# Second feed-forward only for the chosen token-expert pairs, in blocks of 128 slots

**Profile.** How to read it: one execution, slowest core, us unless ns; L and a number is a source line. 1 busy time by engine, 2 the same in 40 slices (tenths; PEclk the granted TensorE clock), 3 DMA queues, 4 the chain that set the end, 5 groups by cost and what they waited for, 6 DMA issues and landing times.

```text
span 334.0 us, 6265 instructions; the slowest of 8 cores (327.7 to 334.0 us)
## 1 busy us (share of the span) xinstructions
PE 278.6 (83%) x1960; PEld 212.7 (64%) x1960; DVE 216.9 (65%) x577; ACT 173.2 (52%) x422; POOL 76.6 (23%) x70
## 2 busy tenths in 40 slices
PE   2796785859989495958977959999899999999995
PEld 2531362636547284644756836767598989999995
DVE  0537458476965568767898776656993477656554
ACT  2366655924796642435587583356663243333331
POOL 1232026373665143433333330200000010000000
PEclk9998797797999969769899997999999999999999
DMA  7997000000000000000000000000000000000000
GB/s 194 302 325 246 1 0 2 0 0 3 1 1 2 0 1 3 0 0 3 0 2 2 2 0 2 1 2 0 1 2 2 2 1 33 0 2 1 3 0 33
DMA packets 2080, 9.81 MB, mean 29 GB/s; under 512 B 240, under 2 KB 384, under 8 KB 1536
## 3 DMA queue, kind: packets, MB, share of 16 engines
q1 hardware_dynamic: 2048, 9.41, 8.8%
HBM read 8.88 MB, written 0.52 MB: 28 GB/s over the span
## 4 chain that ended last, share of the span: by engine, by line
PE 65%; DVE 17%; issue 7%; ACT 4%; DMA 2%; POOL 2%; DVEq 1%; SPq 0%; ACTq 0%; POOLq 0%
PE ps L659 17%; PE ps L448 8%; PE ps L574 7%; PE ps L450 6%; PE ps L449 6%; PE ps L483 4%; DVE x L975 4%; PE ps L508 2%; DMA pt<-vo 2%; PE ps L622 2%; PE ps L526 2%; PE ps L602 2%; PE ps L498 2%; DVE work L962 2%; PE ps L611 1%
## 5 line engine op out<-in xcount | busy, mean ns | idle before, releaser
L768 ACT ACTIVATE work<-ps 128x512 f32<-128x512 f32 x64 | 38.5, 602 | 66.4 <-PE ps L450 64.7
L659 PEld LDWEIGHTS ps<-w_sb,work 128*128 128x128 f32 x512 | 65.1, 191 | 9.0 <-issue 4.9
L659 PE MATMUL ps<-w_sb,work 128*128 128x128 f32 x512 | 67.6, 277 | 2.3 <-DVE x_in L994 2.3
L983 DVE SCALAR_TENSOR_TENSOR work<-work,ps 128x512 f32<-128x512 f32 x64 | 42.5, 681 | 22.0 <-ACT work L768 21.9
L1047 POOL TENSOR_TENSOR work<-work 128x512 f32<-128x512 f32 x32 | 40.6, 1274 | 58.9 <-ACT work L756 58.8
L574 PEld LDWEIGHTS ps<-w,work 128*128 128x128 f32 x256 | 35.4, 208 | 13.9 <-issue 12.1
L574 PE MATMUL ps<-w,work 128*128 128x128 f32 x256 | 38.3, 297 | 6.3 <-POOL work L1047 4.7
L975 DVE SCALAR_TENSOR_TENSOR x<-ps,r,x 128x128 f32<-128x128 f32 x128 | 35.9, 342 | 6.6 <-PE ps L574 5.6
L753 ACT ACTIVATE work<-work 128x512 f32<-128x512 f32 x32 | 20.2, 632 | 35.5 <-DVE work L962 35.4
L1021 POOL TENSOR_TENSOR rs<-vv,minus_half 128x4 f32<-128x4 f32 (+1 forms) x8 | 9.4, 1175 | 112.0 <-DVE vv L838 104.6
L448 PE MATMUL ps<-in_lo,w_hi 128*128 128x512 f32 x48 | 25.1, 522 | 8.1 <-DVE x L975 4.5
(11 more groups left out here) (135 smaller groups left out, 471.6 us busy)
## 6 DMA issues: line engine op xcount, KB each, us to landing
work<-w SPq DMA_DIRECT2D x1, 2048.0 KB, 16.5
w_sb<-w SPq DMA_DIRECT2D x1, 2048.0 KB, 24.8
work<-w10T SPq DMA_DIRECT2D x1, 1024.0 KB, 11.0
w<-w20T SPq DMA_DIRECT2D x1, 1024.0 KB, 19.5
ex<-qk SPq DMA_DIRECT2D x1, 512.0 KB, 3.4
ctx_t<-ctxT SPq DMA_DIRECT2D x2, 256.0 KB, 8.1
x_in<-x SPq DMA_DIRECT2D x2, 256.0 KB, 9.1
pt<-vo SPq DMA_DIRECT2D x1, 512.0 KB, 7.7
```

The lines of the kernel that those rows point to most:

```text
L659: mm = pe.matmul(BANK[yb][:, P * s:P * s + P], s1[:, j % 4, P * s:P * s + P], w21_sb[:, j, :], start=(c == 0 and s == 0), stop=(c == C1 - ...
L768: act.activation(th1[:, j % 2, :], BANK[b], ACT.Tanh, scale=0.5).then_inc(th1_ready[t], 1)
L983: dve.scalar_tensor_tensor(out=s1[:, j % 4, :], in0=th1[:, j % 2, :], scalar=1.0, in1=BANK[hb], op0=ALU.add, op1=ALU.mult).then_inc(free[h ...
```

**Timings so far.**

- time, median of 3 runs: 336.0 us (333.37 to 336.83)
- span of the profiled execution, slowest core: 334.0 us (cores 327.7 to 334.0)
- busy: TensorE matmul (PE) / its weight loads (PEld): 278.6 us (83%) / 212.7 us (64%)
- busy: VectorE (DVE) / ScalarE (ACT) / GpSimd (POOL): 216.9 (65%) / 173.2 (52%) / 76.6 us (23%)
- DMA: 9.81 MB, nearly all in the first tenth of the span
- the chain of waits, by engine: PE 65%, DVE 17%, issue 7%, ACT 4%, DMA 2%, POOL 2%

**Reference program.**

```python
x = x + _L0_xattn_ref(_layernorm(x), ctx_1024, ...)   # attention, 8 heads
x = x + _L0_ffn_ref(_layernorm(x), ...)               # 16 experts, 4 chosen
x = x + _L1_xattn_ref(_layernorm(x), ctx_1024, ...)   # attention, 16 heads
x = x + _L1_ffn_ref(_layernorm(x), ...)               # 8 experts, 2 chosen: the layer that changes

def _L1_ffn_ref(x, choice, W1, W2):                   # W1 (8, 128, 512), W2 (8, 512, 128)
    weights = jax.nn.softmax(jnp.einsum('bsd,ed->bse', x, choice), axis=-1)
    k_w, k_idx = jax.lax.top_k(weights, 2)
    cw = jnp.sum(jax.nn.one_hot(k_idx, 8) * k_w[..., None], axis=-2)
    for e in range(8):
        h = jax.nn.silu(xt @ W1[e]) @ W2[e]
        y = y + cwt[:, e:e + 1] * h
    return y
```

**Modification.** Each token has two chosen experts, so a tile has 1,024 token-expert pairs. Each pair gets a slot: its rank among the pairs of its expert (matmuls with a triangle of ones) plus the start of the expert, rounded up to 128. That takes at most 15 blocks of 128 slots. Eight indirect DMAs scatter the tokens to slots in DRAM, four plain ones read them back; each group of four blocks is transposed on TensorE (turn). Each block belongs to one expert, and its weights, 128 x 1,024 values (512 KB), are fetched from DRAM by an indirect DMA into a ring of six. h1 and y1 of a block are four matmuls of 128 x 128 x 128 each, in plain float32, no longer in split precision. Results go to DRAM (put); eight indirect DMAs gather each token's two rows (get), and acc1 weighs and adds them. The preparation of the second layer's weights goes; at the start they are joined into one DRAM table, and the slots are zeroed. BEHIND is a new string.

All indirect DMAs are issued by GpSimd, which also serves the layer norms (ln_stats) and the first feed-forward (s0), in the order of the list. The diff, cut to its core:

```diff
+BLOCKS = (TILE * K1 - P) // P + E1
+SLOTS = BLOCKS * P
+PER_EXPERT = TILE // P
+GROUP = 4
+GROUPS = -(-BLOCKS // GROUP)
+RING = 6
...
-            ("route_a", 1), ("route_b", 1), ("route_c", 1)]
+            ("route_a", 1), ("route_b", 1), ("rank", 0), ("place", 0), ("scatter", 0), ("route_c", 1), ("share", 0)]
...
+    steps = [("fetch", b) for b in range(RING)] + [("turn", 0)]
+    for b in range(BLOCKS + 2):
+        if b < BLOCKS:
+            steps += [("h1", b)]
+        if 0 <= b - 1 < BLOCKS:
+            steps += [("s1", b - 1)]
+        if 0 <= b - 2:
+            steps += [("y1", b - 2)]
+            if b - 2 + RING < BLOCKS:
+                steps += [("fetch", b - 2 + RING)]
+            if (b - 2) % GROUP == GROUP - 1 or b - 2 == BLOCKS - 1:
+                steps += [("put", (b - 2) // GROUP)]
+        if b % GROUP == 1 and b // GROUP + 1 < GROUPS:
+            steps += [("turn", b // GROUP + 1)]
+    return steps + [("get", s) for s in range(SUBS)] + [("acc1", s) for s in range(SUBS)] + [("store", 0)]
...
-        w11_hi = sb("w11_hi", [P, E1 * C1, P], F32R)
-        w11_lo = sb("w11_lo", [P, E1 * C1, P], F32R)
-        w21_sb = sb("w21_sb", [P, E1 * C1, D])
+        w12_at = sb("w12_at", [P, RING, 2 * F1])
...
+            sp.dma_start(w12[:, 0:F1], w11.rearrange("p e f -> (p e) f")).then_inc(joined, 16)
+            sp.dma_start(w12[:, F1:2 * F1].rearrange("(p e) n -> p e n", e=E1),
+                         w21.rearrange("p (e c) d -> p e (c d)", c=C1)).then_inc(joined, 16)
+            sp.wait_ge(consts, 1)
+            for t in range(TILES):
+                sp.dma_start(slots_in[t].rearrange("(b p) d -> p b d", p=P),
+                             zeros[:, :].unsqueeze(1).to_broadcast([P, BLOCKS, D])).then_inc(zeroed, 16)
 
             for name, j, t in SCHEDULE:
-                if name == "store":
-
-                    wait_emptied(sp, banks_of("y1", E1 * C1 - 1, t)[0], "y1", E1 * C1 - 1, t)
+                if name == "scatter":
+
+                    sp.wait_ge(scattered[t], 16 * SUBS * K1)
+                    for g in range(GROUPS):
+                        n = min(GROUP, BLOCKS - GROUP * g)
+                        rows_in = slots_in[t][TILE * g:TILE * g + P * n, :].rearrange("(b p) d -> p b d", p=P)
+                        sp.dma_start(xb_group[t][g][:, 0:P * n].rearrange("p (b d) -> p b d", d=D),
+                                     rows_in).then_inc(block_loaded[t][g], 16)
+                elif name == "put":
+
+                    b = min(GROUP * j + GROUP, BLOCKS) - 1
+                    wait_emptied(sp, banks_of("y1", b, t)[0], "y1", b, t)
+                    rows_out = slots_out[t][TILE * j:P * b + P, :].rearrange("(b p) d -> p b d", p=P)
+                    sp.dma_start(rows_out, y_rows[t][:, TILE * j:P * b + P].rearrange("p (b d) -> p b d", d=D)
+                                 ).then_inc(put_done[t], 16)
+                elif name == "store":
+
+                    sp.wait_ge(acc_step[t], SUBS * K1)
                     sp.dma_start(out[t], acc[t][:, :, :]).then_inc(stored, 16)
...
+                elif name == "rank":
+
+                    pe.wait_ge(sel_ready[t], 1)
+                    wait_free(pe, b, name, j, t)
+                    picks = sel[t][:, :, :].rearrange("p s e -> p (s e)")
+                    pe.matmul(BANK[b][:, 0:SUBS * E1], earlier[:, :], picks, start=True, stop=False,
+                              skip_group_check=True)
+                    for s in range(SUBS):
+                        later = BANK[b][:, E1 * (s + 1):E1 * (SUBS + 1)].rearrange("p (s e) -> p s e", e=E1)
+                        mm = pe.matmul(later, ones[:, :],
+                                       sel[t][:, s, :].unsqueeze(1).to_broadcast([P, SUBS - s, E1]), start=False,
+                                       stop=(s == SUBS - 1), skip_group_check=True)
+                    mm.then_inc(full[b], 1)
+                elif name == "turn":
+                    pe.wait_ge(block_loaded[t][j], 16)
+                    wait_free(pe, b, name, j, t)
+                    for i in range(min(GROUP, BLOCKS - GROUP * j)):
+                        mm = pe.transpose(BANK[b][:, P * i:P * i + P], xb[t][GROUP * j + i], ident[:, :])
+                    mm.then_inc(full[b], 1)
                 elif name == "h1":
-                    if j == 0:
-                        pe.wait_ge(split_ready[t], 2)
-                        if t == 0:
-                            pe.wait_ge(w11_split, SUBS)
-                    wait_free(pe, b, name, j, t)
-                    mm3(BANK[b], w11_hi[:, j, :], w11_lo[:, j, :], in_hi[t][:, :],
-                        in_lo[t][:, :]).then_inc(full[b], 1)
+                    if j % GROUP == 0:
+                        wait_emptied(pe, banks_of("turn", j // GROUP, t)[0], "turn", j // GROUP, t)
+                    n = BLOCKS * t + j
+                    pe.wait_ge(fetched[n % RING], 16 * (n // RING + 1))
+                    wait_free(pe, b, name, j, t)
+                    for c in range(C1):
+                        mm = pe.matmul(BANK[b][:, P * c:P * c + P], w12_at[:, n % RING, P * c:P * c + P],
+                                       xT[t][:, P * j:P * j + P], start=True, stop=True, skip_group_check=True)
+                    mm.then_inc(full[b], 1)
                 elif name == "y1":
 
-                    c = j % C1
-                    hb, yb = banks_of("h1", j, t)[0], banks_of(name, j - c + C1 - 1, t)[0]
+                    hb, last = banks_of("h1", j, t)[0], last_of_group(j)
+                    yb = banks_of(name, last, t)[0]
                     wait_emptied(pe, hb, "h1", j, t)
-                    if c == 0:
-                        wait_free(pe, yb, name, j + C1 - 1, t)
-                    if t == 0 and j == 0:
-                        pe.wait_ge(prep_a, 4)
-                    for s in range(SUBS):
-                        mm = pe.matmul(BANK[yb][:, P * s:P * s + P], s1[:, j % 4, P * s:P * s + P], w21_sb[:, j, :],
-                                       start=(c == 0 and s == 0), stop=(c == C1 - 1), skip_group_check=True)
-                    if c == C1 - 1:
-                        mm.then_inc(full[yb], 1)
+                    if j % GROUP == 0:
+                        wait_free(pe, yb, name, last, t)
+                    n = BLOCKS * t + j
+                    for c in range(C1):
+                        mm = pe.matmul(BANK[yb][:, P * (j % GROUP):P * (j % GROUP) + P],
+                                       s1[:, j % 4, P * c:P * c + P], w12_at[:, n % RING, F1 + D * c:F1 + D * c + D],
+                                       start=(c == 0), stop=(c == C1 - 1), skip_group_check=True)
+                    mm.then_inc(full[yb] if j == last else y1_done, 1)
...
+                elif name == "place":
+
+                    wait_full(dve, 0, "rank", 0, t)
+                    got = BANK[0][:, 0:SUBS * E1].rearrange("p (s e) -> p s e", e=E1)
+                    counts = BANK[0][:, SUBS * E1:SUBS * E1 + E1]
+                    dve.tensor_tensor(over[t][:, :, :], counts.unsqueeze(2).to_broadcast([P, E1, PER_EXPERT]),
+                                      above[:, :].unsqueeze(1).to_broadcast([P, E1, PER_EXPERT]),
+                                      ALU.is_gt).then_inc(place_step[t], 1)
+                    dve.wait_ge(place_step[t], 1)
+                    flat = over[t][:, :, :].rearrange("p e k -> p (e k)")
+                    dve.tensor_tensor(summed[t][:, :, :], flat.unsqueeze(1).to_broadcast([P, E1, E1 * PER_EXPERT]),
+                                      before[:, :, :], ALU.mult).then_inc(place_step[t], 1)
+                    dve.wait_ge(place_step[t], 2)
+                    dve.tensor_reduce(base[t][:, :], summed[t][:, :, :], AX.X, ALU.add).then_inc(place_step[t], 1)
+                    dve.wait_ge(place_step[t], 3)
+                    dve.tensor_tensor(pos[t][:, :, :], got, base[t][:, :].unsqueeze(1).to_broadcast([P, SUBS, E1]),
+                                      ALU.add).then_inc(free[0], 1)
+                    wait_emptied(dve, 0, "rank", 0, t)
+                    dve.scalar_tensor_tensor(out=pos[t][:, :, :], in0=pos[t][:, :, :], scalar=1.0,
+                                             in1=sel[t][:, :, :], op0=ALU.add,
+                                             op1=ALU.mult).then_inc(place_step[t], 1)
+                    dve.wait_ge(place_step[t], 4)
+                    for s in range(SUBS):
+                        ins = dve.max(p8[t][:, s, :], pos[t][:, s, :])
+                    ins.then_inc(place_step[t], 1)
+                    dve.wait_ge(place_step[t], 5)
+                    dve.tensor_scalar(slot[t][:, :].rearrange("p (s k) -> p s k", k=K1), p8[t][:, :, 0:K1], -1.0, None,
+                                      ALU.add).then_inc(slot_ready[t], 1)
...
+                    dve.tensor_scalar(rows_at[t][:, :], owner[t][:, :], row_at[:, 0:1], None,
+                                      ALU.add).then_inc(owner_ready[t], 1)
...
```

(145 more changed lines are left out.)

91 lines of the change are left out of this document (47 added, 44 removed).

**After the run.** Run time went up by 11.7%.

The kernel takes 374.6 us (374.07 to 395.7, 3 runs) against 336.0 us: 1.117 times as long, 95% interval 1.108 to 1.126. The prediction was 341 us, range 315 to 367. The profiled execution spans 373.0 us on its slowest core (366.3 to 373.0 over the cores).

The account below looks back on a forecast made before the run. It took TensorE to bound the changed stage, its gain given back to scatter, fetch and gather in series: tile 0's gate at 200, 268 after tile 1's placing, 285 before its blocks, 340 at the end; predicted 341 us, range 315 to 367.

Parts of the forecast that it names:

- The saving: TensorE, whole kernel: it loses some 40 us of work; a tile's blocks take 30 us in place of 51.
- The direction: Whole kernel: slower by over 1% at chance 0.50, faster by over 1% at 0.37, within 1% at 0.13.
- routing and placing, tile 0: Behind tile 0's gate at 200 us: routing its tokens and placing them in slots takes 5 us.
- tile 0's scatters: GpSimd's queue, ahead of tile 1's layer norm: eight indirect scatters take 12 us.
- tile 1's attention, up to its gate: Between tile 0's scatters and tile 1's routing: about 45 us, called the forecaster's own estimate.
- routing and placing, tile 1: Behind tile 1's attention: routing and placing take 6 us, which makes 268 us.
- from there to tile 1's first block: After tile 1's scatters: landing and reading back 4 us, transpose and copy 1 us, which makes 285.
- 15 blocks: Tile 1's last stage: blocks take 30 us, plus about 3 for a TensorE clock that falls while it waits.
- a few microseconds: Tile 0's gathers ahead of tile 1's first weight fetches: they can add this much to the sum of 340 us.
- an indirect DMA at 1.5 us: Issue cost on GpSimd, taken between 1.0 and 2.0 us: 31 per tile, 46 us of GpSimd.
- the weights just keeping up at 1.9 us each: Weight fetches at 281 GB/s come every 1.9 us, against blocks of about 2.0 us each on TensorE.
- its way to the other side: Indirect DMAs issue in 1.0 us or less, tile 1's attention takes 38 us: ends near 318 us; faster 0.37.

**Why the prediction was wrong.**

The main cause of the slower time is that the block form puts a chain of transfers between the routing and the end, and that chain costs 40.5 us: with the transfers left out, the same blocks in the same order take 334.1 us against 374.6. The second half is that the smaller TensorE work bought nothing: 28 us less busy time (278.6 to 250.5 us) made 334.1 of 335.1 us. The saving was smaller than the forecast's, too: some 40 us, where busy time fell by 27 in the changed kernel (278.6 to 251.5).

The direction was right and forecast as the likelier side: slower, since the gain on TensorE is given back to scatter, fetch and gather in series. Replacing the 32 scatters and gathers by four plain DMAs gave 15.7 us, so that reason is shown in part; fetches and the trip itself make up the other 24.8. The time, 341 us forecast and 374.6 measured, above the range of 315 to 367, is wrong by terms of the sum. The gate is the group of matmuls that scores the experts for a tile, behind its second attention; the layer norm meant here is the one ahead of that attention. Each term beside what the trace of the kernel after has:

| step of the sum | forecast us | measured us |
|---|---|---|
| tile 0's gate | at 200 | at 198 |
| routing and placing, tile 0 | 5 | 9.3 |
| tile 0's scatters | 12 | 10.1 |
| tile 1's attention, up to its gate | 45 | 63.9 |
| routing and placing, tile 1 | 6 | 9.7 |
| tile 1's scatters | 12 | 10.3 |
| from there to tile 1's first block | 5 | 16.1 |
| 15 blocks | 33 | 37.2 |
| last store, gathers, adding, output | 22 | 18.4 |

**The attention of tile 1, 45 us, is the step that failed most**, by 19 us. The reasoning was that the attention, freed of half of its company, might route earlier; the 45 has no working. In the kernel before it took 67.8 us from layer norm to gate (212.2 to 280.0) with up to 51 us of chunks woven in; to come down to 45, all of the 21 us of company that go (51 less 30) had to be time won. Much of the 67.8 was the attention's own chain: run with nothing woven in, it takes 49.3 us, at a granted clock of 0.57, and with the 30 us of blocks 63.9. So 45 was short even of the bare chain at the clock that it gets alone, and it let tile 0's blocks ride along for nothing. How much of the 49.3 is that low clock stays open: an estimate from full-clock durations of the same matmuls puts the bare chain near 39 us. Starting tile 0's blocks at 210 in place of 236.5, in the kernel without transfers, did not bring the gates closer (77.7 us apart, 77.0 without it).

**From the scatters to tile 1's first block, 5 us, is the second**, by 11 us. The forecast counted landing, reading back and a transpose, and put tile 0's gathers ahead of tile 1's first fetches aside as "a few microseconds". They were 10.2 us, and the first fetch then took 6 us from issue to use. But moving the gathers behind the last fetch gave the kernel nothing (374.4 us): the read-back of the slots slowed beside the fetches, the blocks waited for weights, and on one die ScalarE and VectorE stood for about 8 us on a releaser that stays open (no run isolated it). On the other die, without that wait, the cores ended some 7 us sooner (median 361.7 in place of 369.0). So the gap was not simply the queue's order; several waits of like length lay side by side there.

**Routing and placing, 11 us for both tiles, took 19.** It is a string of small operations, each waiting for the one before: 9.7 us from tile 1's gate to its first scatter. And it is new on the path. Before, routing only weighed the results, so TensorE went straight from the layer norm's transposes into the chunks and was busy 50.3 of the last 54 us, at full clock. In block form no block's matmul can start before the placing: even with the transfers left out, tile 1's first block came 20.3 us after its gate (276.4 to 296.7), and the 15 blocks took 31 us. 20 + 31 is the 51 us that the 32 chunks had taken. Routing and placing are only 9.5 of the 20.3 us; the other 10.8 are the order of the list, in which tile 0's last matmuls, result copy and adding stand on VectorE ahead of the copy for tile 1's first block. With tile 0's blocks started early the 20.3 were 14.5, and the cores at the higher clock ended 6 us sooner. So the gain of the last stage went into placing and into this order; that of the stage between the gates went into waiting for the attention (77 us between the gates against 80).

What held: an indirect DMA at 1.5 us was close (1.25 measured), so scatters and gathers were a little cheaper than forecast; tile 0's scatters did hold up tile 1's layer norm, which without them came 5.6 us sooner after tile 0's gate; the weights just keeping up at 1.9 us each was too kind, since the blocks waited twice, 7 us each time, for their fetch, and took 37.2 in place of 33. Leaving out the fetches alone gave 10.1 us. By the Trainium skill, "DMA: Bandwidth & Descriptors", section "Anatomy of one DMA — SWDGE (gpsimd) path", a GpSimd-issued DMA takes about 2.0 us plus its bytes at 436 GB/s, an estimate of 3.2 us for 512 KB; the first fetch here took some 6 us from its issue to the first matmul on it, with five more issued behind it, so the trace has it longer, and none ran alone.

One sum of the forecast does not come out: its way to the other side, with 1.0 us an issue and 38 us of attention, is said to end near 318 us, and by its own terms ends at 321.

**What to carry to other kernels.**

Work that is taken off the busiest engine is worth nothing where a chain beside it is as long: before costing the saving, ask how long that chain is alone, and do not read its length in company as its price of company. And when a dense layer is made sparse, the routing turns from something that is needed at the end into something that must be finished at the start; count everything from the routing to the first matmul, and from the last matmul to the sum, as new time unless other work of the same size stands beside it. Several waits of equal length in parallel are worth only what all of them together give: gathers out of the way gave the slowest core 0 us, fetches out of the way 10, and neither tells what the rest costs. Where engines walk one list in order, look also at what the tile before has left standing ahead of the first step on the new path.

**What the runs showed of the hardware.**

- The issue of an indirect DMA on GpSimd costs the same for 128 rows of 512 bytes as for 128 rows of 4 KB: 0.94 to 0.99 us busy, one every 1.25 to 1.3 us. A plain DMA issued there was no cheaper (0.82 to 1.03 us); what is saved is only their number.
- A transfer lands later when others are under way: tile 0's plain gather of 512 KB landed in 11.0 us with six weight fetches issued behind it, in 6.0 us without them, and tile 1's, of the same size, in 4.5 us at the end of the kernel.
- With TensorE idle for stretches the granted clock fell to half: the attention's score matmuls took 1.99 us a group in the stretch with PEclk 0.50 (217 to 240 us, TensorE busy for 11.4 of 23 us, and for 6.9 of the 19 us ahead of it) and 1.03 to 1.09 us in the kernel before in the same place (PEclk 1.00, busy for 21.1 of 23 us).
